# A graph layer with attention and experts: a pair inside the last dense tile, the router ahead of 16 pairs, and one-hots in contiguous blocks

### What is the reference?

```python
def _gnn_layer(x, row, col, W, b, g, beta):
    agg = segment_sum(x[col], row)
    h = (x + agg / max(deg, 1)) @ W.T + b
    return silu(layernorm(h) * g + beta)
...
xn = _layernorm(x)
x = x + gnn1(gnn0(xn)) + mix(xn)
y = _layernorm(x)
logits = mean(y, axis=rows) @ Wr + br
rw = softmax(softmax(logits) * scale)
out = sum over the top two experts of w_e * (gelu(y @ W1_e + b1_e) @ W2_e + b2_e)
return x + _layernorm(out + y) * gamma + beta
```

### What does the change do?

Three edits. First, the column one-hots are stored step by step, `[k, c]`, so that one step's weight is contiguous. For the compare, each column value is now written twice side by side, and the iota is stored once, as pairs. Second, TensorE's order at the end of the second layer: pair 23 is turned after 12 column matmuls of the last tile and multiplied after 25, where before both stood behind the whole tile; VectorE and ScalarE get an order written out for the last two pairs (`last_pairs`), in which pair 24's low part stands between the sums and the scaling of pair 23, the low parts of the first nine pairs of `xf` are spread between its steps, and VectorE adds pair 24's beta itself. The turned pairs use three banks (0, 1, 3) and no more four. Third, the router's matmuls, softmaxes and choice come after nine pairs' turning and low parts; the other 16 pairs follow behind the router on all three engines. The diff, cut to its core:

```diff
+XF_BANKS = (0, 1, 3)
+XF_LOWS = ((0, 2), (2, 3), (3, 5), (5, 7), (7, 9))
+XF_EARLY = XF_LOWS[-1][1]
...
-        iota_c = outer[:, 11520:12032].bitcast(F16).rearrange("p (c k) -> p c k", k=8)
+        iota_c = outer[:, 12704:12768].bitcast(F16).rearrange("p (c u) -> p c u", u=2)
...
-        hot_c = [v.bitcast(F16).rearrange("p (c k) -> p c k", k=8) for v in ...]
+        hot_c = [v.bitcast(F16).rearrange("p (k c) -> p k c", k=8) for v in ...]
...
 gpsimd
-            with pool.Fori(2, NP) as p:
+            with pool.Fori(2, NP - 1) as p:
                 affine(1, p)
                 sum_rows(p - 1)
                 residual_beta(p - 1)
+            sum_rows(NP - 2)
+            residual_beta(NP - 2)
...
 scalar
-            act.activation(iota_c, iota16[:, 0:P].unsqueeze(2).to_broadcast([P, P, 8]), ACT.Copy, scale=0.5).then_inc(s_conv, 1)
+            act.activation(iota_c.rearrange("p c u -> p (c u)"), iota16[:, 0:P], ACT.Copy, scale=0.5).then_inc(s_conv, 1)
...
             def second_layer(p, b):
-                last = isinstance(p, int) and p == NP - 1
+                if isinstance(p, int) and p == NP - 1:
+                    zT(1, p, b)
+                    deviations(2, p - 1, 1 - b)
+                    for n in range(*XF_LOWS[0]):
+                        xfT(n)
+                    h_rows(1, p, b)
+                    deviations(1, p, b)
+                    for n in range(*XF_LOWS[1]):
+                        xfT(n)
+                    for n in range(*XF_LOWS[2]):
+                        xfT(n)
+                    silu(1, p)
+                    for n in range(*XF_LOWS[3]):
+                        xfT(n)
+                    deviations(2, p, b)
+                    return
...
-            for p in range(4, NP):
-                xfT(p)
             act.activation(small[:, 316:317], small[:, 317:318], ACT.Exp)
+            for p in range(*XF_LOWS[4]):
+                xfT(p)
             for n in range(3):
                 act.wait_ge(s_exin, n + 1)
                 act.nop(nofuse=True)
                 act.activation(small[:, 8:16], small[:, 0:8], ACT.Exp).then_inc(s_ex, 1)
+            for p in range(XF_EARLY, NP):
+                xfT(p)
...
 tensor
-                    mm(ps[:, bass.ds(at, 512)], hot_c[t // 8 % 3][:, :, t % 8], hot_r[t % RSLOTS],
+                    mm(ps[:, bass.ds(at, 512)], hot_c[t // 8 % 3][:, t % 8, :], hot_r[t % RSLOTS],
...
-            dense(1, NP - 1, 0, 0, 0)
+            agg_free(1, NP - 1, 0)
+            slab_in(1, NP - 1, 0, 0)
+            columns(1, NP - 1, 0, 0, range(0, 12))
+            z_transposes(1, NP - 2, 1)
+            columns(1, NP - 1, 0, 0, range(12, HALF)).then_inc(s_half[1], 1)
+            product(1, NP - 2, 1)
             dense(1, NP - 1, 0, 0, 1)
-            z_transposes(1, NP - 2, 1)
             pe.wait_ge(s_z[1], 2 * NP - 2)
             xf_transposes(0)
+            z_transposes(1, NP - 1, 0)
             xf_transposes(1)
-            product(1, NP - 2, 1)
-            z_transposes(1, NP - 1, 0)
             xf_transposes(2)
-            xf_transposes(3)
             product(1, NP - 1, 0)
-            for p in range(4, 16):
+            for p in range(3, XF_EARLY):
                 xf_transposes(p)
...
-            for p in range(16, NP):
-                xf_transposes(p)
...
             mm(bank[6][:, 0:NE], ones[0:1, :], br_s[:, :], start=False, stop=True).then_inc(s_lg, 1)
+            for p in range(XF_EARLY, NP):
+                xf_transposes(p)
...
 vector
-                dve.tensor_scalar(col_v[:, q % 2, 0:n], bank[5][:, 0:n], -64.0 * PB[q], None, op0=ALU.add)
+                dve.tensor_scalar(col_v[q % 2][:, 0:n, :], bank[5][:, 0:n].unsqueeze(2).to_broadcast([P, n, 2]), -64.0 * PB[q], None,
+                                  op0=ALU.add)
...
-                    dve.tensor_tensor(hot_c[t // 8 % 3], iota_c,
-                                      col_v[:, q % 2, u:u + 8].unsqueeze(1).to_broadcast([P, P, 8]), op=ALU.is_equal)
+                    dve.tensor_tensor(hot_c[t // 8 % 3].rearrange("p k (c u) -> p k c u", u=2),
+                                      iota_c.unsqueeze(1).to_broadcast([P, 8, P // 2, 2]),
+                                      col_v[q % 2][:, u:u + 8, :].unsqueeze(2).to_broadcast([P, 8, P // 2, 2]), op=ALU.is_equal)
...
+            def last_pairs():
+
+                p, q = NP - 2, NP - 1
+                z_low(1, p, 1)
+                normal_h(1, p, 1)
+                z_tile(1, q, 0, 0)
+                dve.tensor_copy(stage[0][:, D:2 * D], tile(xn, NT - 1)).then_inc(s_z[1], 1)
+                outcome_sums(p, 1)
+                z_low(1, q, 0)
+                outcome_scaled(p, 1)
+                for n in range(*XF_LOWS[0]):
+                    xfT_low(n)
+                dve.wait_ge(s_hc[1], q + 1)
+                variances_of(1, xn, q, 0)
+                for n in range(*XF_LOWS[1]):
+                    xfT_low(n)
+                scaled(1, q, 0)
+                dve.wait_ge(s_nr[1], q + 1)
+                dve.tensor_tensor(two(tile(xn, q * 2, 2)), two(tile(xn, q * 2, 2)), both(gvec[1][1]), op=ALU.add).then_inc(s_gb[1], 1)
+                for n in range(*XF_LOWS[2]):
+                    xfT_low(n)
+                outcome_sums(q, 0)
+                for n in range(*XF_LOWS[3]):
+                    xfT_low(n)
+                outcome_scaled(q, 0)
+                for n in range(*XF_LOWS[4]):
+                    xfT_low(n)
...
-            for p in range(4, NP):
-                xfT_low(p)
...
             link(dve.tensor_tensor(tw[1], e8[:, 0:1], tw[0], op=ALU.mult))
+            for p in range(XF_EARLY, NP):
+                xfT_low(p)
```

More of the change, by code:

```diff
@@ L264, in gps_layer @@
         row_v = outer[:, 7616:8640].rearrange("p (b t) -> p b t", b=2)
-        col_v = outer[:, 8640:9152].bitcast(F16).rearrange("p (b t) -> p b t", b=2)
+        col_v = [outer[:, n:n + 512].bitcast(F16).rearrange("p (t u) -> p t u", u=2) for n in (8640, 11520)]
         cell1 = outer[0:1, 9664:10176].bitcast(U16).rearrange("p (b t) -> p b t", b=2)
@@ L270, in gps_layer @@
         xin = [outer[:, 10496 + n * 512:10496 + (n + 1) * 512] for n in range(2)]
-        hot_c = [v.bitcast(F16).rearrange("p (c k) -> p c k", k=8) for v in (ringf[:, 0:512], ringf[:, 512:1024], fvec[:, 0:512])]
+        hot_c = [v.bitcast(F16).rearrange("p (k c) -> p k c", k=8) for v in (ringf[:, 0:512], ringf[:, 512:1024], fvec[:, 0:512])]
         hot_r = [ringf[:, 1024 + n * 256:1280 + n * 256].bitcast(F16) for n in range(6)]
@@ L862, in xfT @@
                 act.wait_ge(s_ft, p + 1)
-                act.activation(xfp[:, p * 2:p * 2 + 2, 0:D], two(bank[p % 4]), ACT.Copy, scale=X_SCALE).then_inc(s_fc, 1)
+                act.activation(xfp[:, p * 2:p * 2 + 2, 0:D], two(bank[XF_BANKS[p % 3]]), ACT.Copy, scale=X_SCALE).then_inc(s_fc, 1)
             for n in range(2):
@@ L889, in second_layer @@
                 silu(1, p)
-                deviations(2, p, b)
+                if not isinstance(p, int) or p < NP - 2:
+                    deviations(2, p, b)
             pairs(act, second_layer)
-            for p in range(4, NP):
+            act.activation(small[:, 316:317], small[:, 317:318], ACT.Exp)
+            for p in range(*XF_LOWS[4]):
                 xfT(p)
-            act.activation(small[:, 316:317], small[:, 317:318], ACT.Exp)
             for n in range(3):
@@ L1922, in outcome, with outcome_sums @@
                     return
+                outcome_sums(p, b)
+                outcome_scaled(p, b)
+            def outcome_sums(p, b):
                 dve.wait_ge(s_y[1], p + 1)
@@ L1938, in xfT_low @@
                 dve.wait_ge(s_fc, p + 1)
-                dve.scalar_tensor_tensor(xfp[:, p * 2:p * 2 + 2, D:2 * D], two(bank[p % 4]), X_SCALE,
+                dve.scalar_tensor_tensor(xfp[:, p * 2:p * 2 + 2, D:2 * D], two(bank[XF_BANKS[p % 3]]), X_SCALE,
                                          xfp[:, p * 2:p * 2 + 2, 0:D], op0=ALU.mult, op1=ALU.subtract).then_inc(s_fl, 1)
+            def last_pairs():
[24 more added lines that the diff above has]
+                    xfT_low(n)
             for l in range(2):
@@ L1980, in _ @@
                 ch.at, ch.n = 0, first + ((NP - 1) // 2 - looped) * 2 * links
+                if l == 1:
+                    last_pairs()
+                    break
                 layer(NP - 1, 0)
                 z_low(l, NP - 1, 0)
-                if l == 1:
-                    for p in range(4):
-                        xfT_low(p)
                 normal_h(l, NP - 1, 0)
                 outcome(l, NP - 1, 0)
-            for p in range(4, NP):
-                xfT_low(p)
             dve.wait_ge(s_mean, 1)
```

10 lines of the change are left out of this document (4 added, 6 removed).

### Where does the old version spend its time?

The page is one execution under the profiler, slowest core; times in us unless marked ns, Lnnn a source line. Parts: engine busy times, 40 slices in busy tenths (PEclk is TensorE's granted clock), DMA queues, the critical chain, the costliest instruction groups (busy, mean ns, idle before and its releaser), DMA issues. The chain is left out here.

```text
span 3041.4 us, 50876 instructions
## 1 busy us (share of the span) xinstructions
PE 2552.5 (84%) x14238; PEld 1577.4 (52%) x14238; DVE 1900.6 (62%) x4816; ACT 1417.6 (47%) x3756; POOL 171.0 (6%) x161
## 2 busy tenths in 40 slices
PE   1775664858688888889999999997999999968997
PEld 0343343424344454446578888884444444445665
DVE  8888978899899999999643222221333333355555
ACT  1875565257566666678622222222222222235665
POOL 0000000000000000000000000000111111114000
PEclk9888887889899999999999999998999999978999
DMA  5000000012144344344364444445444444401000
GB/s 179 18 18 9 15 15 15 35 61 98 73 156 149 114 154 144 120 148 141 139 226 144 154 147 145 149 143 194 136 136 140 135 136 138 140 1 38 28 21 30
DMA packets 167927, 318.02 MB, mean 105 GB/s; under 512 B 30227, under 2 KB 139540, under 8 KB 167764
## 3 DMA queue, kind: packets, MB, share of 16 engines
q1 hardware_dynamic: 115860, 230.55, 23.5%
q10 hardware_dynamic: 51776, 85.24, 7.7%
q0 software_dynamic: 128, 0.26, 0.0%
HBM read 203.09 MB, written 112.92 MB: 104 GB/s over the span
## 5 line engine op out<-in xcount | busy, mean ns | idle before, releaser
L1194 PE MATMUL banks<-outer,ring 128*128 128x512 f16 x2450 | 544.8, 381 | 16.0 <-DMA outer<-table,heavy 9.0
L825 ACT ACTIVATE ring<-banks 128x512 f16<-128x512 f32 (+1 forms) x637 | 367.0, 576 | 340.5 <-POOLq L676 337.3
L1191 PE MATMUL banks<-tabs,ring 128*128 128x257 f16 x2250 | 497.3, 273 | 2.5 <-DMA ring<-counts 2.5
L1192 PE MATMUL banks<-tabs,ring 128*128 128x256 f16 x2250 | 497.2, 272 | 0.0
L1194 PEld LDWEIGHTS banks<-outer,ring 128*128 128x128 f16 x2450 | 239.4, 98 | 302.3 <-issue 23.2
L826 ACT ACTIVATE banks<-banks 128x512 f32<-128x512 f32 (+1 forms) x637 | 368.6, 579 | 0.0
L1849 DVE TENSOR_SCALAR ring<-val,outer 128x512 f16<-128x512 f16 x1102 | 316.0, 345 | 39.6 <-PE banks L1157 38.7
L1157 PE MATMUL banks<-ring 128*128 128x512 f16 x920 | 270.4, 409 | 66.7 <-SPq L565 31.7
L969 PE MATMUL banks<-tabs,xT 128*128 128x512 f32 x400 | 201.9, 652 | 54.2 <-ACT xT L734 54.2
L1191 PEld LDWEIGHTS banks<-tabs,ring 128*128 128x128 f16 x2250 | 218.7, 97 | 32.7 <-DVE big L1887 2.2
L1192 PEld LDWEIGHTS banks<-tabs,ring 128*128 128x128 f16 x2250 | 219.5, 98 | 26.8
(11 more groups left out here) (368 smaller groups left out, 3939.4 us busy)
## 6 DMA issues: line engine op xcount, KB each, us to landing
counts<-ring ACTq DMA_DIRECT2D x84, 896.0 KB, 4.1
ring<-counts SPq DMA_DIRECT2D x94, 800.0 KB, 4.7
ring<-counts SPq DMA_DIRECT2D x94, 768.0 KB, 4.0
outer<-in_fw SPq DMA_DIRECT2D x8, 1024.0 KB, 8.1
outer<-in_x SPq DMA_DIRECT2D x5, 1280.0 KB, 13.5
x_transposed<-xT SPq DMA_DIRECT2D x50, 128.0 KB, 1.7
outer<-in_x SPq DMA_DIRECT2D x25, 256.0 KB, 2.9
xT<-x_transposed SPq DMA_DIRECT2D x25, 256.0 KB, 2.7
```

The lines of the kernel that those rows point to most:

```text
L825: act.activation(held[:, b, 0:q, c, :], cell_bank.rearrange("p (q r) -> p q r", r=P), ACT.Copy, scale=0.25).then_inc(s_cell, 1)
L1191: mm(o[:, 0:D + 1], a, xtab[l][:, cb, D:2 * D + 1], start=cb == 0, stop=False)
L1192: m = mm(o[:, 0:D], a, xtab[l][:, cb, 0:D], start=False, stop=cb == NT - 1)
L1194: m = mm(o, a, xtab[l][:, cb, 0:2 * D], start=cb == 0, stop=cb == NT - 1)
```

### How fast was the old version?

| what | value |
|---|---|
| median of three runs | 3044.67 us |
| profiled execution, its own time | 3043.2 us |
| its span, first to last instruction | 3041.4 us |
| mean granted TensorE clock | 0.944 |
| busy share TensorE / VectorE / ScalarE / GpSimd | 84% / 62% / 47% / 6% |

### What was predicted before the run?

VectorE was taken to bound the step stage (busy 880 of 947 us), a chain the tail. One-hots -4 and tail -15 make -19 us: 3043.2 - 19 + 1.5 = 3025.7, about 3025, range 3013 to 3038.

### Did it help?

Change in run time: -0.78%.

The kernel after the change took 3020.18 us (median of four runs, 3017.55 to 3023.61) against 3044.30 for the kernel before (four runs, 3039.23 to 3049.11): a ratio of 0.9922 [0.9903, 0.9941], or 24 us. Two later comparisons of the same two kernels gave 0.9938 [0.9925, 0.9951] and 0.9939 [0.9926, 0.9953], 18.5 and 18.0 us. The forecast was 3025 (3013 to 3038), 19 us less than before.

A forecast was written before the change was run, and what follows sets the result against it.

The forecast's parts named there:

- part one: Step stage: contiguous one-hots save 6 us through faster weight loads, doubled values cost 2.3; about -4 us net.
- rows ready: Tail: pair 24's rows ready 16 us after its product starts, at 2704.5 (2702 to 2709) instead of 2711.7.
- Part two: Last dense tile: pair 23 handled within it; tile ends four us later, pair 24's product starts about 2688.5, not 2696.5.
- The stall: Last tile: TensorE waits 2 us before pair 23's product, as VectorE is still scaling pair 22.
- Part three: Tail: router ahead of 16 pairs' low parts; three banks and ScalarE become the limit, first expert product 15 us earlier.
- The landing: Tail: arrival of the chosen experts' weights, forecast 5 us before their conversion and so no longer the limit.
- the 6.4 us of the prediction: Tail: time from the router's end to the first weight conversion, taken to keep its length, giving weights there at 2724.2.
- (a): Last tile: the stall lowers TensorE's clock, 25 matmuls take 5.4 us longer, total 3031; chance 0.12.
- (b): Step stage: the weight load stays slow, so the contiguous one-hots cost 2 us, total 3031; chance 0.12.
- (c): Step stage: the compare loses its paired rate, 0.68 towards 1.225 us each, up to +150 us, total 3130 to 3165; chance 0.08.
- (d): Tail: late low parts hide at 0.55 us each, weight arrival binds, tail gives 20 us, total 3014; chance 0.08.
- (e): Tail: table loads and woven low parts hold one another up, 6 us left, total 3036 to 3040; chance 0.1.

The follow-up runs named there:

- the filled stall: Changed kernel with nine more column matmuls of the last tile ahead of pair 23's product: ratio 0.9923 to the kernel before, tail 69.4 us.
- the router last: Changed kernel with the router behind all 25 pairs' low parts again: ratio 0.9966 to the kernel before, tail 75.5 us.
- the eight banks: Changed kernel with eight PSUM banks instead of three for the 16 late pairs: ratio 0.9923 to the kernel before, tail 67.3 us.
- the one-hots alone: Kernel before with only the contiguous column one-hots and doubled column values added: ratio 0.9992, -1.75 us between the medians.
- the tail alone: Changed kernel with the old column one-hots, keeping its other edits: ratio 0.9949 to the kernel before, -16.6 us.

### Why was the prediction right?

It was right in its total, in its main mechanism and nearly so in each landmark of the tail. How close the total came is in part luck: part one gave less than its 4 us, and the 1.6 us behind the first expert product were not in the sum. All in us from the start of pair 23's dense run:

| landmark | forecast | changed kernel |
|---|---|---|
| pair 23's product | 13.3 | 13.3 |
| end of the last tile's columns | 20.5 | 20.5 |
| pair 24's product | 25.1 | 25.1 |
| rows ready | 41.1 | 39.5 |
| mean row | 42.8 | 42.3 |
| router's end | 54.3 | 53.3 |
| last low part's end | 66.4 | 65.9 |
| weight conversion | 65.7 | 65.1 |
| first expert product | 69.5 | 68.8 |

- **Part two.** The stall (2 us forecast, 1.83 measured), its cause (VectorE's scaling of pair 22) and what comes later all came as worked out. I let tile 24's sums and pair 23's SiLU end together, and they nearly do: VectorE starts pair 23's sums 22.6 us behind the run's start, straight behind its last work for pair 24, a copy that took 1.12 us beside a GpSimd addition (last section). With the tile's end 1.9 us earlier (the filled stall) it starts them at 22.2, behind the SiLU, and pair 24's product comes 0.16 us earlier; with the tile's end 1.7 us later (the lower clock behind the stall) the product comes 0.85 later. So the stall came almost free, but with nothing to spare.
- **Rows ready** came 1.6 us earlier than the 16 us that I took, within the bounds given (2702 to 2709, which is 38.6 to 45.6). The hand-over to the mean row took 2.9 us instead of 1.7, as the mean's six matmuls (L1341, L1342) ran at the lower clock level (0.50 granted): 1.86 and 1.06 us, where with the router last they took 1.02 and 0.59 (1.00 granted). So 0.5 remained of it.
- **Part three.** Three banks and ScalarE as the new limit, 0.86 us a pair at the lower clock level at first: as forecast, and confirmed by the eight banks. The landing limits no more: the weights' first transfer is issued at 2714.43; with the 6.4 us of the prediction that is 2720.8 by estimate, 5.4 us ahead of the conversion.
- **Part one** is the step that was off. I took -6 us from the weight loads and +2.3 for the doubled values. The load fell as forecast, and with it the groups beside the pieces by 0.05 us each, 2.8 us in all where I took 4. VectorE's idle time in the stage fell by 6.9 us in the profiled execution but by only 3 to 4 in two of the longer ones (63.6 us with the one-hots alone, 62.9 in the changed kernel's third execution, against 66.7). The doubled values cost 2.1 us, as taken: five of the conversions 5.0 us instead of 2.9. What I did not cost at all is the stretch behind: from the first step to the second layer it is 1508.3 to 1510.1 us in four executions with the old one-hots (mean 1509.3) and 1504.3 to 1511.0 in nine with the new ones (mean 1508.2). On average the stage wins 3.4 us and the first layer gives back 2.3, two thirds, and the part is worth 1 to 2 us, as the totals say (-1.75 alone; 2.0 between the tail alone and both), though neither total is clear of the scatter by itself. That it goes mostly to waits for the counts' loads is seen in the rows (2.5 to 3.2 us with the old one-hots, 3.0 to 5.5 with the new); why is not shown.
- **Rivals.** (a) came true in part: the clock fell behind the stall in some executions, but for 1.7 us, not 5.4; the tail of these executions was 1.3 us longer, the router's slower matmuls included. (b) was wrong: the load depends on the stride. The Trainium skill, TensorE: Matmul & The Clock Gate, section on LDWEIGHTS, prices a load by its columns alone; 144 against 96 ns for equal columns differ from that, and the measurement decides. (c) is what the pairs avert, and its size was right: 100 us. (d) did not come with three banks; with eight the conversion starts 19.0 us behind the mean row, near the 17.9 of the earlier trace rows, but still follows ScalarE's last copy without a wait for the landing. (e) was wrong.

The first comparison's 24 us is 5 more than the sum; the two others, 18.5 and 18.0, show that this lies in the scatter of both kernels: the median of the one before was 3041.4 to 3044.8 in four comparisons, that of the changed one 3020.2 to 3024.3 in three.

### What carries over to other kernels?

A chain that ends in a wait is shortened by moving whole links ahead of work that is not on it, and the gain is read off link by link; the next limit (here three banks) should be worked out before, since it decides how much of the move arrives. A stall on an engine that is not the chain's costs next to nothing, and filling it wins as little (here under 0.2 us); the chain that ends next to it says how much can be won. A layout made for one engine (contiguous weights) has to be paid for on the engine that writes it: here a value stored twice keeps VectorE's packed rate, and without it the changed kernel lost 76 us to the one before (3121.13 against 3044.84).

### What did the runs show of the hardware that was not expected?

- A weight load of 128x128 halves takes 96 ns when a step's weights are adjacent and 144 ns when they are eight elements apart.
- A broadcast value costs nothing as a pair of equal halves read 64 times (0.683 us for 1024 elements) and almost doubles the operation as a single half read 128 times (1.24 us).
- After one and the same stall of 1.8 us TensorE went on at the higher clock level in three executions and partly at the lower one in five. The granted clock over the product and the 25 matmuls was 1.00 in the changed kernel's first execution and 0.81 in its third (the clock is the third number from the end):

```profile
2674.40:2681.70 7.30, 7.30 (x41) 3.99 (x42) 2.05 (x7) 1.40 (x3) 1.76 (x2) 1.00 0.01 2
```

```profile
2676.49:2685.40 8.91, 8.91 (x40) 4.49 (x41) 2.05 (x7) 2.48 (x4) 2.85 (x3) 0.81 0.01 2
```
- VectorE's copy of 128x256 f32 ahead of pair 24's turning took 0.28 to 0.29 us in the eight executions in which GpSimd stood still beside it, and 0.62 to 1.13 in the six in which an addition of GpSimd was running; each time it ended 0.15 to 0.16 us behind that addition. VectorE's two operations just ahead of it (L1910, L1912) ran beside GpSimd's additions too and kept the 0.48 us that they take in the kernel before. First the changed kernel's first execution, then the kernel before:

```profile
2682.39 1.27 POOL L708 TENSOR_TENSOR tabs<-tabs,out_vectors 128x512 f32 x1
2682.69 1.12 DVE L1979 COPY big<-xn 128x256 f32<-128x256 f32 x1
```

```profile
2687.19 0.29 DVE L1952 COPY big<-xn 128x256 f32<-128x256 f32 x1
```
